# Graph layer on one core: one block behind the edge loop, with mixing products from high and low parts, sums two tiles behind, and projection and output in one bank

**Profiler page.** The page is one execution under the profiler, slowest core; times in us unless marked ns, Lnnn a source line. Parts: engine busy times, 40 slices in busy tenths (PEclk is TensorE's granted clock), DMA queues, the critical chain, the costliest instruction groups (busy, mean ns, idle before and its releaser), DMA issues. The chain is left out here.

```text
span 1814.7 us, 26947 instructions
## 1 busy us (share of the span) xinstructions
PE 1636.4 (90%) x7206; PEld 1199.5 (66%) x7206; DVE 1259.0 (69%) x3214; ACT 1055.9 (58%) x3732; POOL 680.7 (38%) x713
## 2 busy tenths in 40 slices
PE   7989979999999999999999999999997477788876
PEld 6867757777777777777777777777775133344343
DVE  6875727778888788888788887888776355432466
ACT  3881224676777777777767777677777244310044
POOL 0001125555555555555555556556553000000001
PEclk9989989999999999999999999999998688899986
DMA  5664317666666666666666666666773522300001
GB/s 184 208 231 156 119 59 236 196 209 205 211 200 209 213 209 209 201 207 217 209 206 210 204 218 212 214 205 204 199 209 98 184 89 89 110 1 0 24 12 45
DMA packets 129671, 300.28 MB, mean 165 GB/s; under 512 B 29089, under 2 KB 50728, under 8 KB 129523
## 3 DMA queue, kind: packets, MB, share of 16 engines
q0 software_dynamic: 63600, 180.17, 29.9%
q1 hardware_dynamic: 60738, 107.59, 20.1%
q10 hardware_dynamic: 5184, 10.81, 1.6%
HBM read 271.40 MB, written 66.58 MB: 186 GB/s over the span
## 5 line engine op out<-in xcount | busy, mean ns | idle before, releaser
L1195 ACT ACTIVATE wv<-vv,expd 128x64 f32<-128x64 f32 x1256 | 316.6, 334 | 2.8 <-ACT expd L1181 0.2
L1207 ACT ACTIVATE old<-old,expd 128x64 f32<-128x64 f32 x1256 | 307.7, 333 | 0.0
L1139 POOL DMA_INDIRECT merge<-new,put_id x157 | 161.7, 1030 | 272.1 <-DVE new L1365 240.0
L1408 PE MATMUL psK<-M_hi,efT_hi 128*128 128x512 f32 x628 | 253.5, 404 | 6.4 <-ACT efT_hi L1165 6.4
L1408 PE MATMUL psV<-M_hi,efT_hi 128*128 128x512 f32 x628 | 255.8, 407 | 0.0
L1409 PE MATMUL psV<-M_lo,efT_hi 128*128 128x512 f32 x628 | 249.3, 397 | 0.0
L1409 PE MATMUL psK<-M_lo,efT_hi 128*128 128x512 f32 x628 | 249.2, 397 | 0.0
L1110 POOL DMA_INDIRECT old<-merge,dst_id x157 | 158.5, 1009 | 136.9 <-DMA merge<-new,put_id 103.9
L1181 ACT ACTIVATE expd<-diff 128x32 f32<-128x32 f32 (+1 forms) x79 | 18.1, 229 | 296.8 <-DVE diff L1346 291.7
L1110 POOL DMA_INDIRECT kv<-kv_table,src_id x157 | 161.0, 1026 | 73.3 <-issue 47.4
L1110 POOL DMA_INDIRECT qc<-q_table,dst_id x157 | 156.1, 994 | 53.8 <-issue 47.8
(11 more groups left out here) (271 smaller groups left out, 3209.4 us busy)
## 6 DMA issues: line engine op xcount, KB each, us to landing
efT<-in_ef_turned_dram SPq DMA_DIRECT2D x78, 512.0 KB
merge<-empty ACTq DMA_DIRECT2D x4, 2640.0 KB, 9.8
rows<-merge SPq DMA_DIRECT2D x40, 264.0 KB, 3.7
row_block<-dst_rows POOLq DMA_DIRECT2D x13, 768.0 KB, 5.9
dst_line<-dst_rows SPq DMA_DIRECT2D x78, 128.0 KB
end_line<-end_rows SPq DMA_DIRECT2D x78, 128.0 KB
kv_table<-kv_out SPq DMA_DIRECT2D x10, 512.0 KB, 3.2
raw<-in_L_gnn_Wr_dram SPq DMA_DIRECT2D x12, 256.0 KB, 4.9
```

The lines of the kernel that those rows point to most:

```text
L1139: pool.indirect_dma_start(out=merge[2 * (p % 2) + u][:, :], out_offset=bass.IndirectOffsetOnAxis(ap=put_id[:, t:t + 1], axis=0), in_=new[p ...
L1195: act.activation(wv[:, u, h * DH:(h + 1) * DH], vv[p % 2][:, u, h * DH:(h + 1) * DH], ACT.Copy, scale=expd[p % 2][:, u, 0, h:h + 1]).then_ ...
L1207: act.activation(rows, rows, ACT.Copy, scale=expd[p % 2][:, u, 1, h:h + 1]).then_inc(old_scaled, 1)
L1408: pe.matmul(out[:, :], efT_hi[b][:, u, c, :], Me_hi[:, c, col:col + D], start=c == 0, stop=False)
```

**Timings so far.**

| | us |
|---|---|
| time, median of 3 runs (1811.6 to 1818.16) | 1811.77 |
| profiled execution, its own time | 1816.82 |
| its span | 1814.7 |
| first keys product (`w_mix`, `xnT`) starts | 1429.78 |
| first queries product starts | 1578.05 |
| first attention product (`kvd`, `qfT`) starts | 1618.75 |
| first product with `Wo` starts | 1701.44 |
| first product of `res` with the identity starts | 1739.31 |
| PE busy over the span | 1636.4 (90%) |
| DVE / ACT / POOL busy | 1259.0 (69%) / 1055.9 (58%) / 680.7 (38%) |

**Task.**

```python
xn = _layernorm(x, axis=-1)
x = x + _L0_gnn_ref(xn, edge_attr_512, src, dst, ...) + _L0_mix_ref(xn[None], w_qkv, w_proj, b_proj)[0]
x = x + _L0_ffn_ref(_layernorm(x, axis=-1)[None], w_up, w_down)[0]

# end of _L0_gnn_ref, once each node's attention sum over its edges is there
out = out @ Wo.T + bo
out = node_feat + out
out = (out - mean) * rsqrt(var + EPS) * gamma + beta      # mean, var over the nodes

# _L0_mix_ref: linear attention over all nodes
q, k, v = split(x @ w_qkv)
qf, kf = elu(q) + 1.0, elu(k) + 1.0
kv = einsum('bhnd,bhne->bhde', kf, v)
z = einsum('bhnd,bhd->bhn', qf, kf.sum(axis=2))
y = einsum('bhnd,bhde->bhne', qf, kv) / (z[..., None] + EPS)
return y @ w_proj + b_proj

# _L0_ffn_ref: products with ternary weights, activations rounded by row
h = round_clamp(relu(bitlinear(x, w_up)))
return bitlinear(h, w_down)
```

**Patch.**

- In the edge loop, SyncE loads the mixing weights into `w_raw` (at pairs 20, 30 and 40). At its end ScalarE casts the key and value thirds into the room of `M_hi`, and VectorE forms the low parts in `M_lo`. `xnT` isn't formed there.
- `mix_and_sums` and `finish` become one block, `ending`. Keys, values and queries are each three float32r products (high by high, high by low, low by high) for one float32 product.
- The transpose of `g` comes two tiles behind the keys. The sums divide the scales by the denominator first; ScalarE makes parts 1 and 2, VectorE part 0, GpSimd part 3 and the node's own row.
- The queries run by columns of nodes; attention follows four groups and the transpose of `y` five groups behind them. `y` is transposed into `qfT`.
- The projection is no stage of its own: its four products start the bank into which `oT` is transposed in the last loop. `b_proj` is added to `beta`. VectorE adds `x` (in `res`) to the bank.
- GpSimd forms `xnT` after the queries, and the ring of banks of the products with `Wo` goes from five to three.

```diff
 # layer
+        xnT, = lies_over(("xnT", [P, C, NP]))
+        xT_lo = keep("xT_lo", [P, C, NP], F32R)
+        oT, = lies_over(("oT", [P, C, NP]))
+        xT_hi = keep("xT_hi", [P, C, NP], F32R)
+        res, wp = lies_over(("res", [P, NT, D]), ("wp", [P, C, D]))
+        M_hi = keep("M_hi", [P, C, 2 * D], F32R)
+        M_lo = keep("M_lo", [P, C, 2 * D], F32R)
...
 # edges, sync
+                if p in (20, 30, 40):
+                    third = (p // 10 - 1) % 3
+                    sp.dma_start(w_raw[:, :, third * D:(third + 1) * D],
+                                 w_qkv.rearrange("(c p) o -> p c o", p=P)[:, :, third * D:(third + 1) * D]).then_inc(w_in, 16)
...
 # edges, scalar, at the end
+            act.wait_ge(w_in, 48)
+            act.wait_ge(v_done, ET)
+            for half in range(2):
+                act.activation(Me_hi[:, :, half * D:(half + 1) * D], w_raw[:, :, (half + 1) * D:(half + 2) * D],
+                               ACT.Copy).then_inc(w_high, 1)
...
 # edges, vector, at the end
-            for c in range(C):
-                dve.tensor_tensor(xnT[:, c, :], xT_hi[:, c, :].bitcast(F32), xT_lo[:, c, :].bitcast(F32), ALU.add)
+            for half in range(2):
+                dve.wait_ge(w_high, half + 1)
+                dve.tensor_tensor(Me_lo[:, :, half * D:(half + 1) * D], w_raw[:, :, (half + 1) * D:(half + 2) * D],
+                                  Me_hi[:, :, half * D:(half + 1) * D].bitcast(F32), ALU.subtract)
...
 # mix_and_sums, tensor: keys and values, then the sums of the same tile
-                for c in range(C):
-                    last = pe.matmul(vb[:, :], xnT[:, c, t * P:(t + 1) * P], w[:, c, 2 * D:3 * D],
-                                     start=c == 0, stop=c == C - 1)
...
-                pe.wait_ge(g_done, t + 1)
...
 # ending
+        kb, vb, gb, kvb = b[0:2], b[2], b[3], b[4:8]
+        ob, tb = [[kvb[0], kvb[1]], [vb, kvb[2]]], kvb[3]
+        ring = [kb[0], kb[1], gb]
+        bk, ph, py, pt, pht, pw = [vb, kvb[0]], [kvb[1], kvb[2]], [kvb[3], kb[0]], kb[1], gb, kvb[1]
...
+        QJ = [(c, n0, nn) for n0, nn in NCH for c in range(C)]
...
 # ending, gpsimd
+            for t in range(NT):
+                u = t % 2
+                pool.wait_ge(scaled, t + 1)
+                if t >= 2:
+                    pool.wait_ge(g_done, t - 1)
+                pool.tensor_tensor(part[:, u, 3, :].rearrange("p (h e) -> p h e", e=DH),
+                                   rows[:, u, 3, 0:D].rearrange("p (h e) -> p h e", e=DH),
+                                   bc(scl2[:, u, 3, :], DH), ALU.mult).then_inc(pool_link, 1)
+                pool.tensor_tensor(v2[:, u, :].rearrange("p (h e) -> p h e", e=DH),
+                                   v2[:, u, :].rearrange("p (h e) -> p h e", e=DH),
+                                   bc(has[:, u, :], DH), ALU.mult).then_inc(pool_link, 1)
+                pool.wait_ge(pool_link, 2 * (t + 1))
+                pool.tensor_tensor(part[:, u, 3, :], part[:, u, 3, :], v2[:, u, :], ALU.add).then_inc(pool_part, 1)
...
+            pool.wait_ge(q_done, len(QJ))
+            for c in range(C):
+                pool.tensor_tensor(xnT[:, c, :], xT_hi[:, c, :].bitcast(F32), xT_lo[:, c, :].bitcast(F32),
+                                   ALU.add).then_inc(xn_added, 1)
...
 # ending, vector
+            def add_parts(t):
+                u = t % 2
+                dve.wait_ge(part0_done, t + 1)
+                dve.wait_ge(act_parts, 2 * H * (t + 1))
+                two = mark(dve.tensor_tensor(part[:, u, 0, :], part[:, u, 0, :], part[:, u, 1, :], ALU.add))
+                dve.wait_ge(step, two)
+                three = mark(dve.tensor_tensor(part[:, u, 0, :], part[:, u, 0, :], part[:, u, 2, :], ALU.add))
+                dve.wait_ge(pool_part, t + 1)
+                dve.wait_ge(step, three)
+                if t >= 2:
+                    dve.wait_ge(g_turned, t - 1)
+                dve.tensor_tensor(g[:, u, :], part[:, u, 0, :], part[:, u, 3, :], ALU.add).then_inc(g_done, 1)
...
+            table_maxima(0)
+            for t in range(NT):
+                before_exp(t, D, k_done, t + 1)
+                table_scales(t)
+                first_part(t)
+                if t >= 2:
+                    dve.wait_ge(kv_added, t - 1)
+                after_exp(t, kf[:, t % 2, :], D)
+                if t >= 1:
+                    add_parts(t - 1)
+                if t == 3:
+                    own_weights()
+                if t + 1 < NT:
+                    table_maxima(t + 1)
...
+            def add(t):
+                dve.wait_ge(back, t + 1)
+                dve.tensor_tensor(res[:, t, :], bk[t % 2][:, :], res[:, t, :], ALU.add).then_inc(added, 1)
 
             def row_stats(t):
-                dve.wait_ge(back, t + 1)
-                m["stats", t] = mark(dve.bn_stats(fst[:, t, :], bk[t % 2][:, :]))
+                dve.wait_ge(added, t + 1)
+                m["stats", t] = mark(dve.bn_stats(fst[:, t, :], res[:, t, :]))
...
 # ending, scalar, in the last loop
-                    keep_row(i)
...
 # ending, tensor
+            def keys_values(to, t, col0):
+                for k in range(C):
+                    x_high, x_low = xT_hi[:, k, t * P:(t + 1) * P], xT_lo[:, k, t * P:(t + 1) * P]
+                    pe.matmul(to[:, :], x_high, w_hi[:, k, col0:col0 + D], start=k == 0, stop=False)
+                    pe.matmul(to[:, :], x_high, w_lo[:, k, col0:col0 + D], start=False, stop=False)
+                    last = pe.matmul(to[:, :], x_low, w_hi[:, k, col0:col0 + D], start=False, stop=k == C - 1)
+                return last
...
+            def queries(j):
+                c, n0, nn = QJ[j]
+                pe.wait_ge(high, NT + j - 1)
+                pe.wait_ge(wq_high, 1)
+                pe.wait_ge(wq_low, 1)
+                to = kb[(NT + j) % 2][:, 0:nn]
+                for k in range(C):
+                    high_part, low_part = wq_hi[:, k, c * P:(c + 1) * P], wq_lo[:, k, c * P:(c + 1) * P]
+                    pe.matmul(to, high_part, xT_hi[:, k, n0:n0 + nn], start=k == 0, stop=False)
+                    pe.matmul(to, high_part, xT_lo[:, k, n0:n0 + nn], start=False, stop=False)
+                    last = pe.matmul(to, low_part, xT_hi[:, k, n0:n0 + nn], start=False, stop=k == C - 1)
+                last.then_inc(q_done, 1)
...
+            def project(t):
+
+                pe.wait_ge(x_in, 48)
+                pe.wait_ge(yT_done, NT)
+                if t >= 2:
+                    pe.wait_ge(added, t - 1)
+                for c in range(C):
+                    pe.matmul(bk[t % 2][:, :], qfT[:, c, t * P:(t + 1) * P], wp[:, c, :], start=c == 0, stop=False)
...
             def turn_back(t):
-                pe.wait_ge(oT_done, len(OJ))
...
-                pe.matmul(bk[t % 2][:, :], ident[:, :], res[:, t, :], start=True, stop=False)
...
+            for t in range(NT):
+                if t >= 2:
+                    pe.wait_ge(high, t - 1)
+                keys_values(kb[t % 2], t, 0).then_inc(k_done, 1)
+                if t >= 1:
+                    pe.wait_ge(v_copied, t)
+                keys_values(vb, t, D).then_inc(v_done, 1)
+                if t >= 1:
+                    add_kv(t - 1)
+                if t >= 2:
+                    turn_g(t - 2)
+            for j in range(len(QJ)):
+                queries(j)
+                if j == 0:
+                    add_kv(NT - 1)
+                if j == 1:
+                    turn_g(8)
+                if j == 3:
+                    turn_g(9)
+                if j >= 4:
+                    attend(j - 4)
+                if j >= 5:
+                    turn_y(j - 5)
+            for j in range(len(OJ)):
                 output(j)
+                if j < 2:
+                    attend(8 + j)
+                if j < 3:
+                    turn_y(7 + j)
...
+            project(0)
+            project(1)
             turn_back(0)
             turn_back(1)
             for i in range(NT + 2):
                 if 0 <= i - 1 < NT:
                     turn_x(i - 1)
+                if i + 2 < NT:
+                    project(i + 2)
+                if 0 <= i - 1 < NT:
                     up(i - 1)
```

More of the change, by code:

```diff
@@ L75, in layer, with lies_over @@
         stored = [top.enter_context(nc.semaphore(f"stored{i}")) for i in range(2)]
+        w_in = top.enter_context(nc.semaphore("w_in"))
         ident = keep("ident", [P, P])
+        def lies_over(*tensors):
+            with ExitStack() as place:
+                return [place.enter_context(nc.sbuf_tensor(name, shape, F32)) for name, shape in tensors]
+        xnT, = lies_over(("xnT", [P, C, NP]))
[5 more added lines that the diff above has]
+        M_lo = keep("M_lo", [P, C, 2 * D], F32R)
         with ExitStack() as early:
@@ L94, in layer @@
                      iota_row, iota_col)
-            xnT = top.enter_context(nc.sbuf_tensor("xnT", [P, C, NP], F32, side="right"))
+            with ExitStack() as place:
```

(219 more changed lines are left out.)

481 lines of the change are left out of this document (122 added, 359 removed).

**Predicted.** TensorE and what it waits for were taken to bound the part behind the edge loop. Terms of -11, -35, -59, +6 and +14 us gave about -85, so 1729 us was predicted, range 1708 to 1752.

**Outcome.** Run time went down by 8.1%.

| | before | after |
|---|---|---|
| time, median | 1812.34 us (10 runs, 1810.79 to 1824.96) | 1667.17 us (9 runs, 1660.96 to 1675.14) |
| ratio after / before | | 0.9192, 95% interval 0.9168 to 0.9216 |
| span of the profiled execution | 1814.7 us | 1663.8 us |
| keys and values (first keys product to first queries product) | 148.3 | 78.8 |
| queries and attention (to the first product with Wo) | 123.4 | 41.4 |

The change makes the kernel 8.1% faster, about 146 us; 1729 us was forecast, with 1708 to 1752 as the range. By the two profiled executions: keys start 11.5 us earlier, the key and value stretch is 69.5 us shorter, queries and attention 82.0 shorter, the products with Wo 8.8 longer (two projections stand at their end) and the last loop 3.3 longer: 150.9 in all.

The account below looks back on a forecast made before the run.

Parts of the forecast that it names:

- Weights loaded in the loop let keys start at 1418.5 us, 11 us earlier: Start of the keys: weights loaded in the edge loop let keys start near 1418.5 instead of 1429.8 us, -11.
- Three float32r products take 1.08 us, a float32 product 0.85, so the split gains nothing: Keys, values and queries: three float32r products take about 1.08 us, one float32 product 0.85 at full clock; no gain.
- A tile of 10.8 us, the stretch 113 us (-35): Key and value stretch: a tile takes 10.8 us against 14.5, the stretch some 113 us in place of 148, -35.
- Queries 43 us with attention and transposes of 18 us between, 61 in all: Queries and attention: queries 43 us instead of 37 (+6), attention and transposes between (+18), an 83 us part gone; -59 together.
- Attention and transposes go in between the queries: Queries stage: attention and transposes run between the queries, +18 us, within a sum of -59.
- The products with Wo take 44 us in place of 38: Products with Wo: 44 us instead of 38 with the last attention between, +6.
- The two first projections hide the node norm: Ahead of the last loop: the first two projections cover the node norm; no size of its own given.
- In the last loop TensorE is the busiest, and each tile grows by 1.3 us (+14): Last loop: a 3.4 us projection replaces 1.7 us of res with the identity; some 1.3 us a tile, +14.
- The way to the other side, a tile period held at 14.5 us by the sums: Tile period stays near 14.5 us, last loop's chain grows to 12 us a tile: about 1822 us; slower 0.02.

**Why the forecast had the direction but not the size.**

**The main cause of the measured 8.1%** is that TensorE's idle time behind the edge loop is gone: it no longer waits for each tile's sums, and the projection fills waits of the last loop. The first part is the larger, 45 to 61 us of about 146; the second is some 39 us by the lengths of the stretches.

- *The sums two tiles behind.* Before, TensorE waited 42.4 us in all for the sums of the tile in hand. In the 2.5 us behind each wait its granted clock was 0.50 to 0.52 eight times and 0.64 twice, the lower of its two levels (1.2 GHz) most of the time, so the tile took 14.5 us at a mean clock of 0.83. With the lag alone put into the kernel before, the key and value stretch went from 148.3 to 97.3 us; with the lag alone taken out of the kernel after, it went from 78.8 to 140.3 us and the time rose by 61 us, to a ratio of 0.9528.
- *The projection as no stage of its own.* Before, the projection and its bias products took 49 us of TensorE in a stage (37.8 and 11.2). After, the bias products are gone, the first two projections (6.9 us) lie over the 5.1 us wait for the node norm, and the other eight in a loop that waits on the other engines, which is 3.3 us longer than before: 49 less 6.9 and 3.3 is the 39 us, in which the products of `res` with the identity, gone from that loop, are counted too. With all of the projection's 35 us left out, the time fell by only 7 us in the stretches and 13 by the ratios. Put back as a stage of its own, without the bias products, it cost 18 us. What the bias products and those products of `res` (16.6 us of TensorE before, none after) are worth was not measured by a run of its own.

Smaller parts: with the weights loaded in the edge loop, TensorE's wait between the edge loop and the first keys product fell from 18.8 to 8.2 us; the three float32r products for one float32 product are worth 7 to 10 us; and one block in place of two takes out the stop between the last product of the projection and the first eight records with Wo, and the wait of 4.0 us for sums of weights that had only then been loaded:

```profile
1690.69 1.12 PE L972 MATMUL kvb<-bp,ones 1*128 1x512 f32 x2
1693.35 3.70 PE L1848 MATMUL bk<-gT,Wo 128*128 128x512 f32 x8 [1.54 <-POOL ident_b L1577]
1701.05 0.38 PE L1904 MATMUL py<-sums,f_ones 128*128 128x2 f32 x2 [4.00 <-DVE sums L1626]
```

Those eight records at 1693.35 are products with Wo too: the table above, as the one before the forecast, counts this stage from 1701, 8 us late, and so puts 8 us of it with queries and attention. Counted from 1693.35 it took 46.0 us before, against 46.7 after, with two projections in it. TensorE's other waits in the attention stage before (3.6, 3.4 and 4.5 us for VectorE's `kvd` and `y`) are gone as well. No runs divide up what is left of the 146 us.

Now the steps of the forecast.

- *Weights loaded in the loop let keys start at 1418.5 us, 11 us earlier.* The gain was right: the wait ahead of them is 10.6 us shorter. That the start fell at 1418.24 is luck, since it lay between 1416.9 and 1435.2 us in executions whose edge loop was the same.
- *Three float32r products take 1.08 us, a float32 product 0.85, so the split gains nothing.* This is the step that failed. The 1.08 came from the busy times of groups in the edge loop, divided by their counts: 0.40 for high by high (and for low by high), 0.28 for high by low. Those records overlap. Where two lines take turns, each line's group counts the overlap for itself, 0.40 us; where one line has four products in a row, they are busy 1.10 us together, 0.28 each. Both groups have the same records, of 0.40 us, with starts 0.23 us apart, so three take 0.69. With one float32 product in place of the three, the kernel was 7 us slower by the ratios (intervals overlap) and 10 us in the two stretches: the split is worth about that. The Trainium skill, "Perfetto Trace Analysis", section "Identifying the Most-Contended Engine", says that matmul busy time is no good measure of how close TensorE is to its limit, because pipelined instructions look smaller in the trace. That it is no good measure, this trace bears out, but in the other direction: records of 0.40 us stand for products that follow each other every 0.23 us, so they look longer.
- *A tile of 10.8 us, the stretch 113 us (-35).* It took 78.8 us (-69.5), about 7.5 us for a tile. Eight triples are 5.6 us in place of 8.6; this one size is 30 of the 34 us missed.
- *Queries 43 us with attention and transposes of 18 us between, 61 in all.* They took 41.4. Of the 20 us missed, 15 are the triples again (the 48 products, 16 of them half as wide, take 28 us), and the rest attention and transposes: 1.25 us for a tile where 18 us for ten tiles are 1.8, and two of the ten lie behind this stretch.
- *Attention and transposes go in between the queries.* That saves nothing that was measured: behind all queries, as a stage of 16.3 us in which TensorE is busy 14.7, it gave the same time (ratio 0.9176 against 0.9192).
- *The products with Wo take 44 us in place of 38.* They took 46.7, the first two projections included; the 38 left out the eight records ahead of 1701.
- *The two first projections hide the node norm.* Right: 6.9 us of products over a wait of 5.1.
- *In the last loop TensorE is the busiest, and each tile grows by 1.3 us (+14).* It grew by 0.34 (6.73 to 7.07 us for a tile) and the stage by 3.3 us. TensorE is the busiest, as forecast (47.4 of 55.9 us), but the loop is a chain over four engines, and with a fuller TensorE its clock stays up: 1.00 in this loop with the projection, 0.65 without it. At half clock the transpose back of `oT` takes 1.9 us for a tile in place of 1.05 and the first ternary product 1.04 in place of 0.60. The 80 transposes of `oT` are busy 10.4 us with the projection and 17.4 without it. So part of the added work is paid by the rest running faster. Without the projection a tile takes about 6.1 us in the steady part of the loop, only 1 us less than with 3.5 us of it.
- *The way to the other side, a tile period held at 14.5 us by the sums.* It did not come: VectorE, the next fullest engine, is busy 66.0 of 78.8 us in the stretch, and TensorE waited 0.3 us for the sums. Its 1822 us does not come out of the forecast's own terms either: with the stretch unchanged and tiles of 12 us in place of 6.73 in the last loop, they add up to about 1801.

The range, 1708 to 1752 us, failed with the size of the triple: one mis-sized price, used in two stages, is 45 of the 62 us between forecast and measurement, and the last loop, forecast at +14 and measured at +3.3, another 10. The mechanism of the largest term, the wait for each tile's own sums, was right.

**What to carry to other kernels.**

Where an engine waits in every tile for the same tile's result, move the user of the result one or two tiles behind before touching the arithmetic: here that was 45 to 61 us, and the cheaper products were some 7 to 10. Products that are off the critical chain belong in a loop that leaves TensorE idle, not in a stage of their own: 35 us of projection cost 7 to 13 there. Price pipelined products by the spacing of their starts, never by a group's busy time over its count.

**What the runs showed of the hardware.**

VectorE's additions slow down beside GpSimd's. The three additions of the sums (lines L1418, L1420, L1425 in both) in the kernel after, and with the lag taken back, where they come when GpSimd has finished; by line, count, then busy and mean ns:

```profile
L1425 DVE TENSOR_TENSOR g<-part 128x512 f32<-128x512 f32 x10 | 15.0, 1503 | 0.9
L1420 DVE TENSOR_TENSOR part<-part 128x512 f32<-128x512 f32 x10 | 13.4, 1344 | 0.3
L1418 DVE TENSOR_TENSOR part<-part 128x512 f32<-128x512 f32 x10 | 9.1, 906 | 0.0
```

```profile
L1425 DVE TENSOR_TENSOR g<-part 128x512 f32<-128x512 f32 x10 | 6.9, 693 | 0.9
L1418 DVE TENSOR_TENSOR part<-part 128x512 f32<-128x512 f32 x10 | 6.9, 692 | 27.4 <-ACT part L1679 27.4
L1420 DVE TENSOR_TENSOR part<-part 128x512 f32<-128x512 f32 x10 | 6.9, 691 | 0.3
```

The same additions take 3.75 us for a tile in place of 2.07. The Trainium skill, "SBUF — State Buffer", section "Who interferes with whom", says that a VectorE instruction with two inputs in SBUF contends with a GpSimd instruction that reads SBUF; these additions agree. Not every such pair shows it: VectorE's product L1410, also with two inputs in SBUF (`rows` and the scales), starts 0.04 us ahead of GpSimd's product L1339 and takes 0.69 us. The slower additions put 17 us on VectorE, 15 of them in the key and value stretch, where it is busy 66.0 of 78.8 us. Whether the stretch would be shorter with these on one engine wasn't tried.

The other is the last loop's clock: what is added to TensorE there also changes the pace of the products that were there already. The same loop ran at a mean granted clock of 1.00 with eight more projections in it and at 0.64 and 0.65 in the two kernels without them, near the lower of the two levels for much of the time, and was only 6 to 7 us longer, end to end, with them.
